# Four chained vision blocks on one core: half-wise sampling indices, layer-norm halves and block copies on ACT, and the criss-cross output accumulated in PSUM

### What does this kernel compute?

```python
x: (4, 128, 32, 32) float32
x = window_attention_block(x)      # layer norm, 8x8 windows, 8 heads, projection; layer norm, fc1, silu, fc2
x = x + dcn(dcn(x))                # deformable conv 1x1 (128->64), then 3x3 (64->128), each with bn and leaky relu
x = x + spatial_attention(group_norm(x))       # 1024 x 1024 scores, width 128
x = gamma * criss_cross(x) + x     # each pixel attends to its row and its column

def _layernorm(x, g, b):
    mu = jnp.mean(x, axis=-1, keepdims=True)
    var = jnp.mean(jnp.square(x - mu), axis=-1, keepdims=True)
    return (x - mu) * jax.lax.rsqrt(var + EPS) * g + b

# dcn: om = conv(x, w_off) + b_off; oy, ox = om[:, :P], om[:, P:2*P]; mask = sigmoid(om[:, 2*P:])
#      bilinear sample of x at (base + offset), times mask, then a product with w

# criss-cross, the last lines
out = jnp.einsum('bciw,bhwi->bchw', v, attn_H)
out = out + jnp.einsum('bchj,bhwj->bchw', v, attn_W)
return gamma[0] * out + x
```

### Which lines change?

Five things. (1) Of each layer norm the second half is normalised on ACT (scale 1/std, bias -mean/std, which DVE computes) and no longer on DVE. (2) The second offset product and the index arithmetic are done in two halves of four tiles, into two banks; POOL waits for each half's indices, and the corner weights are a function of their own, after both. (3) The criss-cross output is accumulated in PSUM for both directions, by rows' halves: 8 products of 128 columns and 16 of 64 with a strided destination, then one DVE pass and one store per half; all four block copies are on ACT. (4) In the prologue the bias products stand ahead of the second pair of first steps, the first q step waits for the biases alone, the ACT add of the output bias stands behind the q and k steps, and the table of SiLU is loaded ahead of the fourth normalised copy. (5) The group norm is applied in halves. The step orders and the fills are new (the fill digits sum to 344, before 373).

```diff
 FILLS = (
-    "cp0700003071001000000033361dj26m0004100070100000",
-    "0310005cj0220000001120000711hf0020f0210000010",
-    "030610020000101002402000000526001000000e631b2",
-    "4500202012100002003002205011a0000000000000000",
+    "2a100000c0001000000600r1329600g08240000a0e00001",
+    "12063b33060000002230101100g00019400000b000h1",
+    "0l30a030000000000002005000000c00300020102005",
+    "270100b0300000000000000220200000000000000006",
 )
...
# POOL
                 pool.wait_ge(table2_written[b % 2], at(table2_written[b % 2], b // 2))
-                pool.wait_ge(idx_ready, at(idx_ready, b, 2))
                 for t in range(TILES):
+                    if t % 4 == 0:
+                        pool.wait_ge(idx_ready, at(idx_ready, b, 2 + t // 4))
...
# ACT
+            def xt_odd(b, n):
+                act.wait_ge(nmr_ready, at(nmr_ready, b, n // 2 + 1))
+                for t in range(4):
+                    last = sc.activation(xt[:, 4 + t, :], ps[:, 1, P * t:P * (t + 1)], ACT.Identity,
+                                         bias=nmr[:, t:t + 1], scale=rstd[:, 4 + t:5 + t])
+                last.then_inc(xt_act, 1)
...
                 normed(b, 1)
-                yield
-                if b == 0:
-                    act.wait_ge(folded, 1)
-                sc.activation(x0[:, :], x0[:, :], ACT.Identity, bias=BOUT).then_inc(x0b_ready, 1)
                 yield
...
                     if b == 0 and hf == 0:
-                        act.wait_ge(buf_done, 1)
+                        act.wait_ge(bias_v, 2)
...
                 if b == 0:
+                    act.wait_ge(folded, 1)
+                sc.activation(x0[:, :], x0[:, :], ACT.Identity, bias=BOUT).then_inc(x0b_ready, 1)
+                yield
...
                 normed(b, 2)
                 yield
+                nc.scalar.preload_act_table_set(SILU)
                 normed(b, 3)
-                yield
...
                 act.wait_ge(c_pT, at(c_pT, b))
-                for n in range(3):
+                for n in range(4):
                     last = sc.copy(bd[W * n:W * (n + 1), :, W * n:W * (n + 1)],
                                    ps[W * n:W * (n + 1), YB + 2, :].rearrange("p (u x) -> p u x", x=W))
...
# DVE, normed_of
+                if hf:
+                    v.scalar_tensor_tensor(nmr[:, :], mv[:, 4:8, 0], -1.0, rstd[:, 4:8], ALU.mult,
+                                           ALU.mult).then_inc(nmr_ready, 1)
+                    return
...
-                for n in range(2):
+                for n in (1, 0):
                     normed_of(b, n)
...
# DVE, second sampling
-                dve.wait_ge(om2, at(om2, b))
...
-                om = ps[:, 2, 0:TILES * 32].rearrange("p (t n) -> p t n", n=32)
-                sampling(b, om, bs2[:, :, :], TAPS, 1, idx2[:, s2, :, :], w42[:, s2, :, :, :])
+                for hf in range(2):
+                    dve.wait_ge(om2, at(om2, b, hf + 1))
+                    om = ps[:, 2 + hf, 0:4 * 32].rearrange("p (t n) -> p t n", n=32)
+                    indices(b, om, bs2, TAPS, 1, idx2[:, s2, :, :], slice(4 * hf, 4 * hf + 4), 2 + hf)
+                    yield
+                corner_weights(b, TAPS, 1, w42[:, s2, :, :, :])
                 yield
...
# DVE, criss-cross output
-                v.scalar_tensor_tensor(yo[:, :], banks(YB, 2), GBV, x4[:, :], ALU.add, ALU.add).then_inc(y_part, 1)
-                dve.wait_ge(y_part, at(y_part, b))
-                yield
-                for hi in range(2):
-                    yv = yo[:, :].rearrange("p (y h x) -> p h y x", h=2, x=W // 2)[:, hi, :, :]
-                    dve.wait_ge(c_out, at(c_out, b, 2 + hi))
-                    v.tensor_tensor(yv, yv, ps[:, cout_bank(b, hi), :].rearrange("p (x y) -> p y x", y=H),
-                                    ALU.add).then_inc(y_ready, 1)
+                for hf in range(2):
+                    dve.wait_ge(c_out, at(c_out, b, hf + 1))
+                    if b and hf == 0:
+                        dve.wait_ge(y_stored, at(y_stored, b - 1))
+                    v.scalar_tensor_tensor(yo[:, half_of(hf)], ps[:, YB + hf, :], GBV, x4[:, half_of(hf)],
+                                           ALU.add, ALU.add).then_inc(y_ready, 1)
                     yield
...
# PE, second offset product
-                pe.wait_ge(off_sb, at(off_sb, b, 1))
-                fill(b, 2)
-                pe.wait_ge(off_sb, at(off_sb, b, 2))
-                for t in range(TILES):
-                    last = mm(ps[:, 2, 32 * t:32 * t + 3 * TAPS],
-                              shifted_off[:, TROWS * t:TROWS * (t + 1), :].rearrange("c y x -> c (y x)"),
-                              stack[:, :], start=True, stop=True)
-                last.then_inc(om2, 1)
-                yield
+                for hf in range(2):
+                    pe.wait_ge(off_sb, at(off_sb, b, hf + 1))
+                    for t in range(4 * hf, 4 * hf + 4):
+                        last = mm(ps[:, 2 + hf, 32 * (t % 4):32 * (t % 4) + 3 * TAPS],
+                                  shifted_off[:, TROWS * t:TROWS * (t + 1), :].rearrange("c y x -> c (y x)"),
+                                  stack[:, :], start=True, stop=True)
+                    last.then_inc(om2, 1)
+                    yield
...
# PE, criss-cross output
-                for hi in range(2):
-                    if hi and b != last_b:
-                        pe.wait_ge(y_part, at(y_part, b))
-                    for l in range(4):
-                        last = mm(ps[:, cout_bank(b, hi), P * l:P * (l + 1)], vh[:, 4 * hi + l, :], bd[:, 8 + 4 * hi + l, :],
-                                  start=True, stop=True)
+                for yb in range(2):
+                    for l in range(4):
+                        mm(ps[:, YB + yb, P * l:P * (l + 1)], va[:, 4 * yb + l, :], bd[:, 4 * yb + l, :],
+                           start=(l == 0), stop=False)
+                    rows_of = ps[:, YB + yb, :].rearrange("p (y x) -> p x y", x=W)
+                    for k in range(TILES):
+                        cols = bd[:, TILES + k, :].rearrange("p (x y) -> p x y", y=H)[:, :, H // 2 * yb:H // 2 * (yb + 1)]
+                        last = mm(rows_of[:, 4 * k:4 * k + 4, :], vh[:, k, :], cols, start=False, stop=(k == TILES - 1))
                     last.then_inc(c_out, 1)
                     yield
```

More of the change, by code:

```diff
@@ L46 @@
 EXP_AND_LN = "natural_log_exp_and_others"
+SILU = "silu_and_others"
 W_COLS = {}
@@ L74 @@
     "SP": (
-        "100211322033123"
+        "1002113220033112233"
     ),
@@ L80 @@
     "ACT": (
[L81 to L85, removed]
+        "0000000000000000000000000000000111111111100100101111111101110110100100111011012200202222202202010121"
@@ L86 @@
+        "0100001002220200220102020022010211002202001000110201000001001001202201220100020001331031333033302233"
+        "2213111211133313111213311211231211313311112122321131331121111311212313231331111113122212133323222222"
+        "3222222232222222232232322222322233223222232222223233223333333333333333333333333333333333333333333333"
+        "333333"
     ),
     "DVE": (
-        "0000000000000000000110110011101111011101100101111001102212200012100200210020210202100220201102100200"
-        "1102200102022110212030320303021020013131231311213312113112213331211313122113213133322133231121213131"
@@ L90 @@
-        "1122322232222232222323223222233232222332322233333333333333333333333333333333"
+        "0000000000000000000110110011001011101101110010111110011022122000121002001211020102202012200201100210"
+        "0200110200102022211220133203301012023001213223121131213311321211323311212113311213133332213231311122"
+        "3311223323223222223222223322322223323222323322333333333333333333333333333333"
     ),
     "PE": (
-        "0000000000000000000000000000000000000011111101101001011111111111111111011010011011000111111101220002"
@@ L94 @@
[L94 to L97, removed]
+        "0000000000000000000000000000000000011011111001001001111111111101111101101101011011001111111022100022"
@@ L98 @@
+        "2202020102101102101000002022200022022120020220220102101022022000102001010210200001000202101010220222"
+        "2102300320001000011330332303200212123211131113133311121331113312231121131331113312311222113133111231"
+        "3111131323312121331333113111131113221221311323233222222322222222322222222232322232222232223232322223"
+        "222222222233322232333333333333333333333333333333333333333333333333333333333333"
     ),
@@ L193, in build @@
         rstd = sb("rstd", [P, TILES])
+        nmr = sb("nmr", [P, TILES // 2])
         q2 = sb("q2", [P, NWIN, 2, S])
@@ L308, in build @@
         rstd_ready = signal("rstd_ready", 4)
-        xt_ready = signal("normed_pixel_major", 4)
+        xt_ready = signal("normed_pixel_major", 2)
+        nmr_ready = signal("scaled_mean_ready", 2)
+        xt_act = signal("normed_pixel_major_act", 2)
         n_ready = signal("normed_ps", 4)
@@ L338, in build @@
```

(120 more changed lines are left out.)

6 lines of the change are left out of this document (1 added, 5 removed).

### Where does the old version spend its time?

How to read it: one execution, slowest core, us unless ns; L and a number is a source line. 1 busy time by engine, 2 the same in 40 slices (tenths; PEclk the granted TensorE clock), 3 DMA queues, 4 the chain that set the end, 5 groups by cost and what they waited for, 6 DMA issues and landing times. The chain is left out here.

```text
span 723.6 us, 10669 instructions
## 1 busy us (share of the span) xinstructions
PE 601.8 (83%) x4223; PEld 410.7 (57%) x4223; DVE 430.7 (60%) x895; ACT 305.9 (42%) x541; POOL 345.4 (48%) x370
## 2 busy tenths in 40 slices
PE   8796678894985998999989999889678988659974
PEld 4574345652644576665656677656445655436753
DVE  4534445646788666777876568686746656742313
ACT  2522463221452653426464555265244435115551
POOL 9200041777774277776041777772247777500000
PEclk9757777897898999999998999999799999979996
DMA  4000231333352233343223333333423333200000
GB/s 145 2 1 30 58 90 39 104 105 124 102 157 86 68 105 104 96 126 100 58 61 102 102 101 94 98 102 91 120 60 97 101 103 98 76 30 0 1 2 29
DMA packets 52121, 57.34 MB, mean 79 GB/s; under 512 B 39810, under 2 KB 40680, under 8 KB 51944
## 3 DMA queue, kind: packets, MB, share of 16 engines
q0 software_dynamic: 16224, 42.13, 19.8%
q1 hardware_dynamic: 35848, 14.55, 7.1%
HBM read 45.96 MB, written 10.69 MB: 78 GB/s over the span
## 5 line engine op out<-in xcount | busy, mean ns | idle before, releaser
L574 POOL DMA_INDIRECT g2t<-table2a,idx x144 | 145.4, 1010 | 87.6 <-issue 63.9
L574 POOL DMA_INDIRECT g2t<-table2b,idx x144 | 146.1, 1014 | 83.3 <-issue 83.3
L1045 DVE TENSOR_TENSOR g2t<-g2t,w 128x1152 f32<-128x1152 f32 x64 | 84.0, 1353 | 34.5 <-DMA g2t<-table2b,idx 17.9
L1228 PE MATMUL ps<-identb 128*128 128x512 bf16 x373 | 98.4, 396 | 6.7 <-DMA identb<-in_identb 2.6
L562 POOL DMA_INDIRECT g1t<-table,idx x32 | 32.8, 1024 | 110.7 <-DMA table<-y 101.9
L1538 PE MATMUL ps<-va,paT 128*128 128x128 f32 x512 | 64.6, 279 | 6.9 <-ACT paT L771 6.9
L1538 PEld LDWEIGHTS ps<-va,paT 128*128 128x128 f32 x512 | 60.1, 192 | 14.7 <-ACT paT L771 10.1
L1512 PE MATMUL ps<-ka,qa 128*128 128x512 f32 x128 | 62.3, 611 | 0.5 <-DVE x L1102 0.5
L1096 DVE TENSOR_REDUCE nmx<-ps 128x1 f32<-128x1024 f32 x32 | 39.0, 1218 | 39.6 <-PE ps L1512 39.5
L1228 PEld LDWEIGHTS ps<-identb 128*128 128x128 bf16 x373 | 35.9, 101 | 46.1 <-issue 7.1
L771 ACT COPY paT<-ps 128x512 f32<-128x512 f32 x64 | 36.7, 587 | 53.2 <-PE ps L1530 52.8
(11 more groups left out here) (231 smaller groups left out, 1042.9 us busy)
## 6 DMA issues: line engine op xcount, KB each, us to landing
table<-y SPq DMA_DIRECT2D x16, 256.0 KB, 4.0
g2t<-table2a,idx POOLq DMA_INDIRECT x144
g2t<-table2b,idx POOLq DMA_INDIRECT x144
x<-in_x SPq DMA_DIRECT2D x4, 512.0 KB, 3.8
table2a<-y SPq DMA_DIRECT2D x8, 256.0 KB, 3.7
table2b<-y SPq DMA_DIRECT2D x8, 256.0 KB, 3.7
out<-yo SPq DMA_DIRECT2D x4, 512.0 KB, 3.1
wt<-in_weights SPq DMA_DIRECT2D x1, 1218.5 KB, 6.1
```

Of the source, the lines that this page charges most:

```text
L574: g.indirect_dma_start(out=g2t[:, t % SLOTS, tap, :], out_offset=None, in_=table2[b % 2], in_offset=bass.IndirectOffsetOnAxis(ap=idx2[:, b ...
L1045: last = v.tensor_tensor(gv[:, part, :], gv[:, part, :], wv[:, part, :].to_broadcast([P, 2 * TAPS, CH]), ALU.mult)
L1228: mm(ps[:, bank, :].rearrange("p (n k) -> p n k", k=P), identb[:, :], identb[:, :].unsqueeze(1).to_broadcast([P, BANK // P, P]), start=Tru ...
```

### How fast was the old version?

| | us |
|---|---|
| median of 3 runs | 730.99 (726.35 to 734.36) |
| the profiled execution, its own time | 725.37 |
| its span in the trace | 723.6 |
| PE busy / weight loads busy | 601.8 / 410.7 |
| DVE / ACT / POOL busy | 430.7 / 305.9 / 345.4 |
| `fill` products (L1228), busy | 98.4 (373 products) |

### What did the forecast say?

No engine was taken as full; PE is busiest, and the wait chain ends through the second sampling's gathers, then PE's work on them. Sum: -7 -2.5 -2 -2 +2.5 = -11 us of 730.99, so 720 us, range 706 to 734.

### What happened to the run time?

| | before | changed |
|---|---|---|
| median of 11 runs, us | 726.55 (722.87 to 734.36) | 718.41 (716.14 to 721.83) |
| profiled execution, us | 725.37 | 720.44 |
| its span in the trace, us | 723.6 | 718.4 |

The account below looks back on a forecast made before the run.

Parts of the forecast that it names:

- The favoured outcome, faster by over 1%: Whole kernel: faster by over 1%, chance 0.55; within 1% had 0.31, slower by over 1% 0.14.
- The small terms of the sum: Prologue -2.5 us, later normalisations -2 us, SiLU table loaded earlier -2 us, longer output end +2.5 us.
- Sampling, -7 us: Second sampling: half the product and index arithmetic let the first gather start earlier, 7 us together over the images.
- the 3 us per image put on halving: Second sampling: first gather at best 3 us earlier per image, with not every start on the path.
- Prologue, -2.5 us: Prologue: normalisation side by side, bias products out of q's way, residual's bias add out of ACT's way; 2.5 us saved.
- Normalisation on two engines, -2 us: Later layer norms: DVE and ACT each normalise one half side by side instead of DVE doing both; 2 us saved.
- SiLU table earlier, -2 us: SiLU activation table: loading it earlier saves 2 us.
- Output, +2.5 us at the end: Criss-cross output, kernel's end: 48 PE records in place of 32, fourth block copy on ACT; 2.5 us longer.
- The rival, clock and ACT in order, 740 us: Several stages: PE waits for fuller in-order ACT's half and drops its clock, giving 740 us; slower by over 1%: 0.14.

### Why the time fell by 0.8%, and where the prediction was right or wrong

The main cause is the second sampling by halves: the offset product and the index arithmetic are cut in two, POOL starts its 72 gathers on the first half's indices, and the new step orders put other images' work behind that first half instead of ahead of it. Since an image's gathers take about 95 us (93.0 to 97.6 us in all kernels run), the idle time before them is on the path. Over the four images it was 84.4 us before and 71.8 us in the changed kernel. With the sampling made whole again at the first half's place, all else kept, it was 80.4 us and the kernel took 724.96 us, 0.999 of the kernel before, where the changed kernel has 0.9918; with the whole work at the second half's place it was 88.1 us and 731.5 us, ratio 1.0107. With the halves alone in the kernel before, in the old orders, the ratio was 0.9971, with an interval that touches 1. So the rest of the change, new orders included, shows no gain without the halves, the halves alone have at most a part of it, and together they have it. By the interval of each run, halving in the new orders is worth 1.5 to 9 us. The fills, the prologue and the group norm by halves were never put back alone, so gains and losses among them that cancel are not excluded.

The idle time is one term of the span, and the others move with it. POOL's timeline cuts the span into five terms, one profiled execution for each kernel (rounded, so a sum can be off by 0.1):

| us | start to the end of the first image's first gathers | idle before the four second samplings | the four runs of 72 gathers | from there to the end of the next image's first gathers, three times | after the last gather | span |
|---|---|---|---|---|---|---|
| before | 99.9 | 84.4 | 378.0 | 65.7 | 95.7 | 723.6 |
| changed | 105.3 | 71.8 | 380.5 | 66.6 | 94.2 | 718.4 |
| sampling whole, first half's place | 105.5 | 80.4 | 377.3 | 64.8 | 94.1 | 722.1 |
| sampling whole, second half's place | 105.1 | 88.1 | 375.8 | 66.0 | 96.4 | 731.4 |
| norm on DVE alone | 101.0 | 78.5 | 382.2 | 64.3 | 94.6 | 720.6 |

Against the kernel before, the changed kernel lost 5.5 us in the first image and 2.5 us in the gathers themselves. Against the changed kernel, 16.4 us more idle time cost 13.0 us of span in one case and 8.6 us more cost 3.7 us in the other, so the idle sum gives the direction of the change and not its size.

Point by point:

- **Total.** The prediction was 720 us, from -11 us on 730.99. The changed kernel took 718.41 us, but over more runs the kernel before has 726.55, so the gain is 8.1 us by the medians and 6 us (4 to 8) by the ratio. The favoured outcome, faster by over 1%, did not come; it lies at 0.8%. That the time was near is partly luck: the gain was put 3 to 5 us too high and the starting time was 4.4 us too high, and in 720 the two errors largely cancel. The small terms of the sum failed.
- **Sampling, -7 us.** Right in mechanism, roughly in size: about 5 us by the kernel with the sampling whole at the first half's place, where POOL's idle time grew by 0.6, 1.9, 3.5 and 2.6 us in the four images. The step that was thin is the 3 us per image put on halving. The prediction saw that DVE's other work stands in between, but not that halving in the old orders then saves little (idle sum 82.9 against 84.4 us); where the first half stands in each engine's order decides, and this was read from no row.
- **Prologue, -2.5 us.** The step that failed is that an earlier q product makes the image earlier. The product did start 2.3 us earlier (16.18 against 18.48 us), but PE then stood idle for 3.25 us before the scores, its granted clock fell sooner, and the scores took 5.10 us instead of 3.70. At 39 us the changed kernel was 0.2 us behind. The length of the gap does not explain it alone: with the norm back on DVE the gap was 3.27 us and the scores took 4.38 us. The scores before, changed, and with the norm on DVE:

```profile
26.31 3.70 PE L1307 MATMUL ps<-k,q 64*128 64x128 f32 x32 [2.45 <-ACT vb L449]
```

```profile
25.15 5.10 PE L1326 MATMUL ps<-k,q 64*128 64x128 f32 x32 [3.25 <-ACT vb L448]
```

```profile
26.16 4.38 PE L1318 MATMUL ps<-k,q 64*128 64x128 f32 x32 [3.27 <-ACT vb L448]
```

  The windows from 20 to 30 us of the two kernels, before and then changed (length, then busy time of PE, weight loads, DVE, ACT and POOL, granted clock, DMA share, GB/s):

```profile
20.00:30.00 10.00, 7.55 (x53) 5.95 (x51) 5.76 (x7) 6.04 (x10) 2.12 (x2) 0.90 0.00 0
```

```profile
20.00:30.00 10.00, 6.75 (x49) 6.54 (x48) 5.25 (x12) 4.88 (x8) 2.05 (x2) 0.72 0.01 2
```

  A granted clock of 0.50, as both kernels have it from 30 to 40 us, is the level of 1.2 GHz.
- **Normalisation on two engines, -2 us.** Nothing that was measured; the intervals are too wide to exclude 2 us. To give ACT its half early, DVE serves the second half first, so the first half waits for the second's statistics: its normalisation began 4.3 us after the transposes of PE (67.34 to 71.65), before 3.5 us after them (64.92 to 68.45). In the first image's second norm the time from the transposes of PE to the first fc1 product was 7.11 us before (64.92 to 72.03) and 7.52 us changed (67.34 to 74.86), and 7.11 us again with the norm back on DVE alone (63.38 to 70.49). That kernel took 717.87 us, ratio 0.9898 (0.9842 to 0.9954). The stretch in the changed kernel:

```profile
67.34 1.94 PE L1252 MATMUL ps<-wt,x 128*128 128x128 f32 x8 [0.61 <-DVE x L1011]
...
71.65 1.37 DVE L963 TENSOR_SCALAR xt<-ps,mv,rstd 128x128 f32<-128x128 f32 x4
71.76 1.50 ACT L610 ACTIVATE xt<-ps,nmr,rstd 128x128 f32<-128x128 f32 x4 [0.23 <-DVE nmr L958]
73.07 1.97 PE L1264 MATMUL ps<-wt,xt 128*128 128x128 f32 x8 [3.78 <-DVE xt L963]
74.22 0.59 ACT L616 COPY xn<-ps 128x512 f32<-128x512 f32 x1 [0.96 <-PE ps L1264]
74.83 1.28 ACT L697 ACT_TABLE_LOAD   x1
74.86 5.76 PE L1402 MATMUL ps<-xn,fc_g 128*128 128x512 f32 x8
76.12 0.58 ACT L616 COPY xn<-ps 128x512 f32<-128x512 f32 x1
```

- **SiLU table earlier, -2 us.** Nothing in the first image, by the same rows: the load of 1.28 us now stands between the two copies that feed fc1 and holds up the second. From fc1's start to the first activation it was 2.14 us before (72.03 to 74.17) and 2.12 us changed (74.86 to 76.98). No run took this part alone. The Trainium skill, page "ScalarE: Activation LUTs", section "What ACT_TABLE_LOAD costs", gives about 1283 ns for the load and about 1380 ns for a drain with it; the trace agrees with the first, and shows the load 0.02 us behind the copy ahead of it (74.81 to 74.83) and ACT's next copy 0.01 us behind the load (76.12), so only 1.28 us has to be hidden here.
- **Output, +2.5 us at the end.** The sign was right, the size too large: 1.0 us, from 10.96 us (with the old output and the same copies) to 11.99 us. The prediction started from 3.45 us for 16 records, read in the kernel before where the granted clock was 0.50 (712 to 716 us). In the changed kernel six fill products run while ACT copies, the clock was 1.00 from 712 to 716 us, and 16 records of 64 columns took 1.90 us. With the old output put back the whole kernel took 718.62 us, ratio 0.9909 (0.9878 to 0.994), so this part too shows no effect on the whole.
- **The rival, clock and ACT in order, 740 us.** Seen only in part: the first image reached its first gather at 95.44 us, before at 89.99. With the norm on DVE it was 90.94 us, so most of that loss goes with the norm on ACT. The end of the first gathers says the same: 105.1 to 105.6 us in the four profiled kernels with the norm on ACT, 101.0 and 101.7 us in the two with the new orders and the norm on DVE. Most of the difference was there before the second norm: that norm's transposes began at 67.34 us in the changed kernel and at 63.38 us with the norm on DVE, and from 30 to 50 us the granted clock was 0.50 and 0.75 against 0.67 and 0.98. Yet the kernel with the norm on DVE had no shorter profiled span (720.6 us): its lead was gone by the last image's sampling, where POOL idled 23.62 us against 16.89 and the granted clock from 520 to 530 us was 0.50 against 1.00. That execution took 722.64 us where its kernel's median is 717.87, so this loss at the end may belong to the one execution; what set off either drop of the clock stays open.

### What carries over to other kernels?

Where a long run of transfers has a nearly fixed length, look at the idle time just before it and cut the chain to its first transfer, not the engines' totals: moving some 10 us of normalisation (half of the 21.1 us that it took on DVE) to ACT was worth nothing measurable, while later starts of the gathers came back as time (16.4 us more idle cost 13.0 us of span, 8.6 us more cost 3.7 us). Add up the whole chain with it, since an idle time that shrinks because the work ahead of it came later gains nothing: the first image's shrank by 6.0 us and its gathers began 0.6 us earlier. Halving a stage paid here only with an order in which nothing for another image stands ahead of the first half's steps; undo halves and order in separate runs, since each alone can look worthless or harmful. Before a job is split over two engines, see whether the second engine's share makes the first piece wait for the last input.

### What did the runs show of the hardware?

- A stage that starts earlier can run at a lower clock: PE stood idle for 3.25 us from 21.9 us on in place of 2.45 us from 23.9 us on, the granted clock over the 20 to 30 us window was 0.72 in place of 0.90, and the scores took 1.4 us longer. With nearly the same gap (3.27 us from 22.9 us on, norm on DVE) the window had 0.84 and the scores took 0.7 us longer, so the length of the gap alone does not set the cost.
- 16 float32 PE records with a strided destination of 64 columns took 1.90 us, about as long as 16 with a plain destination of 128 columns (1.95 us), at a granted clock of 1.00: halving the columns saved next to nothing while the weights stayed 128x128. No run has 64 columns without the stride, so what the stride adds is not shown.
- The same kernel's time moves with its granted clock: with the sampling whole at the first half's place, the runs with a mean clock of 0.911 to 0.914 took 719.5 to 719.7 us and those with 0.891 to 0.909 took 723.1 to 730.3 us.
